# One block of attention and experts: slot table by one-hot matmuls, shared rows stored from another buffer, scores from bf16 parts

**Profile.** The page is one execution under the profiler, slowest core; times in us unless marked ns, Lnnn a source line. Parts: engine busy times, 40 slices in busy tenths (PEclk is TensorE's granted clock), DMA queues, the critical chain, the costliest instruction groups (busy, mean ns, idle before and its releaser), DMA issues.

```text
span 644.2 us, 10056 instructions
## 1 busy us (share of the span) xinstructions
PE 523.4 (81%) x2920; PEld 375.5 (58%) x2920; DVE 345.6 (54%) x581; ACT 261.6 (41%) x385; POOL 260.1 (40%) x239
## 2 busy tenths in 40 slices
PE   1988917789984998989849888999499989979971
PEld 0875615557762775567626665777366646657740
DVE  6197514364651657456627871668265625845420
ACT  1531101254442355454445742556435424545510
POOL 3005770146422443374334663434425434444310
PEclk9997957989997999999969999999779999998967
DMA  7639811365357248963494858546933384342322
GB/s 304 240 121 120 253 56 45 107 223 153 67 139 120 40 77 222 159 179 65 104 234 130 255 107 108 150 117 135 232 73 65 70 106 87 51 67 51 50 33 33
DMA packets 36604, 79.67 MB, mean 124 GB/s; under 512 B 5361, under 2 KB 16881, under 8 KB 34113
## 3 DMA queue, kind: packets, MB, share of 16 engines
q0 software_dynamic: 12992, 27.62, 24.4%
q1 hardware_dynamic: 14304, 42.17, 21.1%
q10 hardware_dynamic: 9248, 9.18, 8.8%
HBM read 54.09 MB, written 24.72 MB: 122 GB/s over the span
## 4 chain that ended last, share of the span: by engine, by line
PE 59%; issue 9%; DVE 9%; DMA 8%; ACT 5%; another core or an unknown queue 4%; ACTq 3%; DVEq 0%; SPq 0%; POOL 0%
PE psum L966 28%; PE psum L992 8%; DMA q_pack<-q_parts 6%; PE psum L1075 5%; PE psum L995 4%; PE psum L927 3%; PE psum L1085 3%; PE psum L1057 3%; PE psum L1041 3%; ACT wsplit L481 2%; PE psum L976 2%; DMA xn<-x 1%; DVE negm L799 1%; PE psum L1043 1%
## 5 line engine op out<-in xcount | busy, mean ns | idle before, releaser
L966 PE MATMUL psum<-wsplit,xgT 128*128 (+1 forms) x660 | 176.6, 418 | 2.7 <-DVE xgT L710 2.7
L387 POOL DMA_INDIRECT out<-ysb,tab x48 | 80.5, 1677 | 173.9 <-ACT ysb L514 169.0
L966 PEld LDWEIGHTS psum<-wsplit,xgT 128*128 128x128 f32 x660 | 126.8, 199 | 30.8 <-issue 2.8
L966 PE MATMUL psum<-wsplit,zT 128*128 (+1 forms) x336 | 98.9, 434 | 17.8 <-issue 11.3
L992 PE MATMUL psum<-k_pack,q_pack 48*128 48x256 f32 x256 | 67.5, 346 | 24.2 <-DMA q_pack<-q_parts 24.2
L966 PEld LDWEIGHTS psum<-wsplit,zT 128*128 128x128 f32 x336 | 65.8, 206 | 33.7 <-issue 20.8
L799 DVE TENSOR_REDUCE negm<-psum 128x4 f32<-128x512 f32 x64 | 60.1, 955 | 37.4 <-PE psum L995 36.8
L514 ACT ACTIVATE ysb<-psum,tab 128x512 f32<-128x512 f32 x48 | 32.9, 685 | 89.4 <-PE psum L966 88.3
L992 PEld LDWEIGHTS psum<-k_pack,q_pack 48*128 48x128 f32 x256 | 40.4, 197 | 48.5 <-issue 38.0
L367 POOL DMA_INDIRECT xg<-xn_rows,tab x47 | 51.7, 1099 | 41.0 <-DMA tab<-slot_table 24.3
L553 ACT ACTIVATE xn<-psum 128x1536 f32<-128x1536 f32 x32 | 46.5, 1453 | 52.6 <-PE psum L1043 47.8
(11 more groups left out here) (149 smaller groups left out, 646.3 us busy)
## 6 DMA issues: line engine op xcount, KB each, us to landing
wraw<-wexp SPq DMA_DIRECT2D x17, 1024.0 KB
wraw<-wexp SPq DMA_DIRECT2D x17, 512.0 KB
q_pack<-q_parts ACTq DMA_DIRECT2D x18, 256.0 KB
q_parts<-stage ACTq DMA_DIRECT2D x12, 256.0 KB, 2.7
xn<-x SPq DMA_DIRECT2D x4, 512.0 KB, 5.6
xn_rows<-xn SPq DMA_DIRECT2D x8, 256.0 KB, 6.6
ctxs<-x SPq DMA_DIRECT2D x8, 256.0 KB
out<-ctxs SPq DMA_DIRECT2D x8, 256.0 KB
```

The costliest lines, as they stand in the source:

```text
L387: nc.gpsimd.indirect_dma_start(out=out, out_offset=rows_of(s), in_=ysb[:, par, :], in_offset=None, compute_op=ALU.add).then_inc(y_out[par] ...
L966: last = MM(dst, lhs(a, k), split_weights(place, w, c), start=m == 0, stop=m == len(products) - 1)
```

**Timings so far.**

| what | value |
|---|---|
| median of 3 runs | 641.38 us (638.42 to 642.9) |
| profiled execution, own time | 645.91 us |
| its span | 644.2 us |
| PE busy | 523.4 us, 81% |
| PE weight load busy | 375.5 us, 58% |
| VectorE (DVE) busy | 345.6 us, 54% |
| ScalarE (ACT) busy | 261.6 us, 41% |
| GpSimd (POOL) busy | 260.1 us, 40% |
| DMA | 79.67 MB in 36604 packets, 16881 of them under 2 KB |
| chain that ended last | PE 59%, issue 9%, DVE 9%, DMA 8%, ACT 5%, unknown queue 4% |

**Computes.**

```python
x = L0_attn_x                                    # [4, 256, 512] f32
xn = _layernorm(x)
# attention: H, G, HD = 32, 8, 16; four heads share a k/v group
q, k, v = xn @ Wq, (xn @ Wkv) split by group
scores = where(causal, -inf, q @ k.T)
ctx = softmax(scores * HD ** -0.5) @ v
att = ctx @ Wo + bo
# experts: NE, TOPK = 16, 4
s = sigmoid(xn @ gate_w.T) + bias
topk_w, topk_idx = top_k(s, 4); topk_w /= sum(topk_w)
out = sum over chosen e of topk_w * ((silu(xn @ Wg[e].T) * (xn @ Wu[e].T)) @ Wd[e].T)
out += (silu(xn @ Sg.T) * (xn @ Su.T)) @ Sd.T
return x + att + out
```

**Modification.** The slot table is made on chip: VectorE builds one-hot rows and columns of each choice's slot, GpSimd multiplies the columns by token numbers and by three bf16 parts of the gates, and TensorE sums 96 small products into PSUM, from which VectorE makes the table. The shared expert's result goes to `ysb` and is stored from there. q and k are split in three bf16 parts, stored to DRAM head-contiguous and packed as six products (96 rows); maxima have two bf16 rows; scores for the maxima of the first query tile leave the second key tile out.

```diff
-QROWS = 3 * HD
+TERMS = ((0, 0), (1, 0), (2, 0), (0, 1), (1, 1), (0, 2))
+QROWS = len(TERMS) * HD
-    q_parts = nc.dram_tensor("q_parts", [QF * P, 2, T], F32, kind="Internal").ap()
-    k_parts = nc.dram_tensor("k_parts", [P, 2, NTOK], F32, kind="Internal").ap()
+    q_parts = nc.dram_tensor("q_parts", [B, 3, HD, H, T], BF16, kind="Internal").ap()
+    k_parts = nc.dram_tensor("k_parts", [3, G, HD, NTOK], BF16, kind="Internal").ap()
...
-        q_pack = sb("q_pack", [P, H // 2, T], F32R)
-        k_pack = sb("k_pack", [P, B, T], F32R)
+        q_pack = sb("q_pack", [P, H, T], BF16)
+        k_pack = sb("k_pack", [P, G, T], BF16)
...
 def pack_half(eng, half, b):
-            for row, (kpart, qpart) in enumerate(((0, 0), (1, 0), (0, 1))):
-                base = 64 * half + HD * row
-                eng.dma_start(k_pack[base:base + HD, :, :].rearrange("r c t -> r (c t)").bitcast(F32),
-                              k_parts[2 * HD * b + half * HD:2 * HD * b + (half + 1) * HD, kpart, :]).then_inc(packed[half], 16)
-                eng.dma_start(q_pack[base:base + HD, :, :].bitcast(F32),
-                              q_parts[half * T:(half + 1) * T, qpart, :].rearrange("(h r) t -> r h t", r=HD)
-                              ).then_inc(packed[half], 16)
+            heads = slice(H // 2 * half, H // 2 * (half + 1))
+            groups = slice(G // 2 * half, G // 2 * (half + 1))
+            for first, parts_ in ((0, 3), (3, 2), (5, 1)):
+                rows = slice(HD * first, HD * (first + parts_))
+                eng.dma_start(q_pack[rows, heads, :].rearrange("r h t -> r (h t)"),
+                              q_parts[b, 0:parts_, :, heads, :].rearrange("c r h t -> (c r) (h t)")).then_inc(packed[half], 16)
+            for i, (_, part) in enumerate(TERMS):
+                eng.dma_start(k_pack[HD * i:HD * (i + 1), groups, :].rearrange("r c t -> r (c t)"),
+                              k_parts[part, 2 * b + half, :, :]).then_inc(packed[half], 16)
+
+        def q_rows(b, f, part):
+            return q_parts[b, part, :, P // HD * f:P // HD * (f + 1), :].rearrange("r h t -> h r t")
... sync engine, shared stage
             for t in range(NT):
                 sp.wait_ge(shared_done, t + 1)
-                sp.dma_start(out[t * P:(t + 1) * P, :], base[:, t % 2, :]).then_inc(stored, 16)
                 if t + 2 < NT:
-                    sp.wait_ge(stored, 16 * (t + 1))
                     load_base(t + 2)
+                sp.dma_start(out[t * P:(t + 1) * P, :], ysb[:, t % 2, :]).then_inc(stored[t % 2], 16)
...
-                if t == NT - 3:
-                    sp.wait_ge(scattered, 16 * NT * TOPK)
-                    sp.dma_start(tab[:, :, :].rearrange("p s c -> p (s c)"), table).then_inc(table_back, 16)
... gpsimd
-            for j in range(NT):
-                for k in range(TOPK):
-                    nc.gpsimd.indirect_dma_start(
-                        out=table.rearrange("p (s c) -> (p s) c", c=2),
-                        out_offset=bass.IndirectOffsetOnAxis(ap=tpos_i[:, 3, j, k:k + 1], axis=0),
-                        in_=pair[:, j, k, :], in_offset=None).then_inc(scattered, 16)
-            pool.wait_ge(table_back, 16)
+            for k in range(TOPK):
+                pool.wait_ge(cols_set, k + 1)
+                for c in range(2):
+                    nc.gpsimd.tensor_tensor(col_token[:, k, :, c], at_col[:, k],
+                                            token_b[:, c, :].rearrange("p (t a) -> p t a", a=1).broadcast_to([P, NT, NCOL]),
+                                            ALU.mult).then_inc(tokens_set, 1)
+            for f in range(QF):
+                pool.wait_ge(parts_out[f], 48)
+            for k in range(TOPK):
+                for c in range(3):
+                    nc.gpsimd.tensor_tensor(col_gate3[:, k] if c == 2 else col_gate[:, k, :, c], at_col[:, k],
+                                            gate3[:, c, :, k:k + 1].broadcast_to([P, NT, NCOL]), ALU.mult).then_inc(gates_set, 1)
...
+            pool.wait_ge(tab_ready, 1)
... scalar, in a step of the sequences
-                            act.dma_start(q_parts[g * P:(g + 1) * P], stage[:, :, g, :].bitcast(F32)).then_inc(parts_out[g], 16)
+                            for c in range(3):
+                                act.dma_start(q_rows(b + 1, g, c), parts[:, c, g, :]).then_inc(parts_out[g], 16)
... vector
             def low_part(n, f, src):
                 dve.wait_ge(hi_done, n + 1)
-                V.tensor_tensor(stage[:, 1, f, :], src, stage[:, 0, f, :].bitcast(F32), ALU.subtract).then_inc(lo_done, 1)
+                if n:
+                    dve.wait_ge(lo_done, n)
+                op(V.tensor_tensor(rest, src, parts[:, 0, f, :], ALU.subtract))
+                op(V.tensor_copy(parts[:, 1, f, :], rest))
+                V.tensor_tensor(parts[:, 2, f, :], rest, parts[:, 1, f, :], ALU.subtract).then_inc(lo_done, 1)
...
+            def columns(k):
+                slots = siota[:, :].rearrange("p (a n) -> p a n", a=1).broadcast_to([P, NT, NCOL])
+                V.tensor_tensor(at_col[:, k], slots, row_col[:, 1, :, k:k + 1].broadcast_to([P, NT, NCOL]),
+                                ALU.is_equal).then_inc(cols_set, 1)
+                V.tensor_tensor(at_row[:, k], lane[:, :].rearrange("p (a n) -> p a n", a=1).broadcast_to([P, NT, P]),
+                                row_col[:, 0, :, k:k + 1].broadcast_to([P, NT, P]), ALU.is_equal).then_inc(rows_set, 1)
... maxima: one split of the negated maxima in two bf16 rows per half
+                if g % 4 == 3:
+                    dve.wait_ge(negm_done, QT * (m + 1))
+                    whole, remainder = (negm[:, g // 4, c].rearrange("p h q -> p (h q)") for c in range(MROWS))
+                    op(V.tensor_copy(negm_b[:, :], whole))
+                    V.tensor_tensor(remainder, whole, negm_b[:, :], ALU.subtract).then_inc(negm_split, 1)
... tensor
             def scores_for_max(b, m, g, lo_count=None):
                 for qt in range(QT):
-                    for pr in range(2):
-                        dst = 2 * qt + pr
-                        for r in range(2):
-                            MM(psum[:, dst, r * T:(r + 1) * T],
-                               q_pack[lo:lo + QROWS, REP * (g % 4) + 2 * pr + r, qt * P:(qt + 1) * P],
-                               k_pack[lo:lo + QROWS, g % 4, :], start=r == 0, stop=False, skip_group_check=True)
-                        last = MM(psum[:, dst, :].rearrange("p (r n) -> p r n", r=2)[:, :, qt * P:(qt + 1) * P],
-                                  ident_b[:, :], mask_b[:, :].rearrange("p (a n) -> p a n", a=1).broadcast_to([P, 2, P]),
+                    keys = (qt + 1) * P
+                    for r in range(REP):
+                        MM(psum[:, qt * (1 + r // 2), (r % (REP // (qt + 1))) * keys:(r % (REP // (qt + 1)) + 1) * keys],
+                           q_pack[0:QROWS, REP * g + r, qt * P:(qt + 1) * P], k_pack[0:QROWS, g, 0:keys],
+                           start=r % (REP // (qt + 1)) == 0, stop=False, skip_group_check=True)
+                    for half in range(qt + 1):
+                        heads = REP // (qt + 1)
+                        last = MM(psum[:, qt + half, :].rearrange("p (r n) -> p r n", r=heads)[:, :, qt * P:(qt + 1) * P],
+                                  ident_b[:, :], mask_b[:, :].rearrange("p (a n) -> p a n", a=1).broadcast_to([P, heads, P]),
                                   start=False, stop=True, skip_group_check=True)
                     last.then_inc(max_ps, 1)
...
+                if n == 3:
+                    pe.wait_ge(rows_set, TOPK)
+                    pe.wait_ge(tokens_set, 2 * TOPK)
+                    for m in range(NT * TOPK):
+                        last = MM(psum[:, PV, 0:2 * NCOL], at_row[:, m // NT, m % NT, :],
+                                  col_token[:, m // NT, m % NT].rearrange("p c n -> p (c n)"), start=m == 0,
+                                  stop=m == NT * TOPK - 1, skip_group_check=True)
+                    last.then_inc(table_ps, 1)
+                if n == 5:
+                    pe.wait_ge(tab_ready, 1)
+                    pe.wait_ge(gates_set, 3 * TOPK)
+                    for c in range(2):
+                        for m in range(NT * TOPK):
+                            src = (col_gate[:, m // NT, m % NT].rearrange("p c n -> p (c n)") if c == 0 else
+                                   col_gate3[:, m // NT, m % NT, :])
+                            last = MM(psum[:, PV, (2 + 2 * c) * NCOL:(4 + c) * NCOL], at_row[:, m // NT, m % NT, :], src,
+                                      start=False, stop=m == NT * TOPK - 1, skip_group_check=True)
+                    last.then_inc(table_ps, 1)
... scores proper: the same three matmuls, on 98 bf16 rows instead of 49 f32r rows
```

More of the change, by code:

```diff
@@ L105, in block_program @@
         ebias_sb = sb("ebias_sb", [P, NE], F32)
-        stage = sb("stage", [P, 2, QF, T], F32R)
-        q_pack = sb("q_pack", [P, H // 2, T], F32R)
```

(78 more changed lines are left out.)

82 lines of the change are left out of this document (51 added, 31 removed).

**Effect.** The kernel now needs 6.5% less time.

The changed kernel takes 600.26 us in the median of 10 runs (596.53 to 607.14), the kernel before 641.31 us in 10 runs beside it (637.59 to 649.2). The ratio is 0.9354, with a 95% interval of 0.9313 to 0.9394: 41 us less. The two profiled executions lie 48.1 us apart (spans of 596.1 and 644.2 us), so a stage read from the two traces carries a few microseconds of scatter.

What follows compares the result with a forecast made beforehand. Bounds: TensorE's columns in routed experts and attention, long stretches without compute in the shared-expert stage. 24 + 20 + 12 - 8 = 48 us, from 641 to about 593, then 590 us with shorter scores proper; 8 in 10 between 562 and 617.

Steps and rivals of the forecast that it cites:

- premise that TensorE runs almost without a gap: Long stage of routed experts and attention: TensorE runs almost without a gap, so its columns set the pace.
- A round of scores falls from 2.40 to 1.35 us: Scores for the maxima: 1.05 us less per round, 34 us in 32 rounds, 70% credited, 24 us.
- The q and k scores proper shorten a little: Scores other than those for the maxima: slightly shorter, taking the forecast from about 593 to 590 us.
- The 32 scatter issues hold the queue: Shared-expert stage: if the scatter issues hold the queue, their stalls go; some returns as one-hot building, 20 us credited.
- the two stalls of 23.4 us: Shared-expert stage: ScalarE stands 13.96 and 9.45 us on an unnamed queue.
- The strongest way to the other side: Stall from instruction traffic, VectorE limiting rounds, tripled small stores delaying four packings 6 us each; near 665 us; slower 0.04.
- That side's other two points: VectorE becomes the limit of the rounds; tripled small stores push each of the four packings 6 us later.
- Added work costs 8 us: 96 one-hot matmuls, about 4 us, and serial splitting ahead of the first packing, about 4 us.
- Rows are read in 8 KB runs instead of 1 KB: Packing: TensorE waits 24.2 us for packed q; same bytes in longer runs, half credited, 12 us.

**Why the prediction was right in time and direction, and where its terms were off.**

The prediction was 590 us, with 562 to 617 us as the range; the kernel took 600.3 us, 41 us less than before. **The main cause is the scores in bf16 parts: with that part alone the kernel took 610.6 us against 642.7 us, 32.1 us less; with the table and the store alone it took 633.2 us, 9.5 us less.** The two add up to the whole within their intervals (30 to 38 us and 5 to 17 us). The prediction's premise that TensorE runs almost without a gap in the sequences was too strong: it was busy for 426.4 of their 488.7 us before.

*"A round of scores falls from 2.40 to 1.35 us and 70% of that shows, 24 us in all."* The mechanism was right, and both sizes were off. A round fell to 1.04 us. The estimate took 0.53 ns per column from context matmuls of 49 columns that follow each other every 26 ns; the changed kernel's matmuls of 128 and 256 columns follow each other every 60 and 108 ns, which is 0.47 and 0.42 ns per column, so a matmul of 49 columns was a poor gauge for wide ones. The Trainium skill, "TensorE: Matmul & The Clock Gate", section "Wait — 56ns, not 53.3ns?", states that start-to-start never drops below about 25 ns however small the matmul is, and the trace agrees with 26 ns. The share that shows was put too high for this kernel: with every round issued twice, so that each took 1.08 us more on TensorE, the changed kernel took 616.2 us instead of 600.3, 46% of the 34.6 us in 32 rounds. By that run the rounds are worth 15.9 us, and up to 9 us more for the 0.28 us by which even a doubled round was shorter than before: an estimate of 16 to 25 us. The 24 us lie inside because the round came out shorter and the share smaller than assumed, which is luck. What hides part of the rest is what the prediction named: with less TensorE work to hide behind, the waits for other engines' results grew from the kernel before to the changed one (for VectorE's split of z from 5.5 to 9.1 us, for the expert rows that ScalarE evicts from 2.1 to 6.8 us), and with doubled rounds the first was back at 4.3 us.

Why a round got short was not asked in the prediction, which counted columns. With all 256 keys and all four masks put back, but in bf16, a round takes 1.26 us; before, twelve matmuls of the same columns took 2.40 us. So the type carries 1.14 us of the 1.36 us, and the keys left out 0.22 us. The weight loads show one side of it (line, operation, operands, count, busy us, mean ns), before and after:

```profile
L992 PEld LDWEIGHTS psum<-k_pack,q_pack 48*128 48x128 f32 x256 | 40.4, 197 | 48.5 <-issue 38.0
```

```profile
L1075 PEld LDWEIGHTS psum<-k_pack,q_pack 96*128 96x128 bf16 x256 | 20.5, 100 | 29.2 <-issue 24.4
```

Before, the twelve matmuls of a round took 0.20 us each on average, as long as one f32 load. The Trainium skill, "TensorE: Matmul & The Clock Gate", section "Weight-path perf modes — Fast Weight Load (FWL) and DoubleRow", states that the fast load is on for 128 weights of a type that is not FP32; the 100 against 197 ns go the same way. Whether the load or the f32r columns themselves set the old pace was not separated by a run, but the trace before speaks for the load:

```profile
69.67 3.02 PE L966 MATMUL psum<-wsplit,xgT 128*128 128x512 f32 x12
72.62 0.50 PE L992 MATMUL psum<-k_pack,q_pack 48*128 48x256 f32 x2
```

Twelve matmuls of twice as many columns, also f32r and each with an f32 load, start within 2.95 us, one every 0.25 us, where a round's matmuls of 256 columns came every 0.20 us; and the bf16 masks of 256 columns in the old round took as long as the rest (0.21 us from 232.51 to 232.72).

*"The q and k scores proper shorten a little", 3 us.* Three matmuls of 512 columns went from 0.92 us (149.62 to 150.54 in the trace before) to 0.65 us (157.94 to 158.59 after), 0.27 us in that step; over all 32 steps they last 23.6 us by the traces instead of 30.5. The term was there: 6.9 us of TensorE time. How much of it shows was not run; half of it, the share measured for the rounds, would be about the 3 us put down (an estimate).

*"The 32 scatter issues hold the queue and so the two stalls of 23.4 us; 20 us come back."* Right in mechanism. With the scatters left out of the kernel before (its output then lacks the routed experts' sums) it took 625.0 us instead of 642.7, 17.7 us less, and ScalarE no longer waited for an unnamed queue. Before, it waited 26.1 us for one in three waits, the two stalls among them; with the scatters kept and only the scores changed, 27.8 us. The strongest way to the other side, that instruction traffic and not the scatters stalled ScalarE, is answered to this extent: without scatters there is no stall, and between 76 and 110 us the trace before records no packet on its two instruction queues. What ScalarE waits for while they run stays open. That side's other two points did not come either: the small stores did not push the packing later (TensorE waited less for it), and VectorE, though its share of the chain grew to 17%, did not become the limit (TensorE still has 48% of it). Its sum was also off: four times 6 us and the 8 us added to 641 make 673 us, not 665.

*"Added work costs 8 us."* It cost more. The split of q and k in three parts ahead of the shared expert delays the latter by 6.6 us (47.1 to 53.7 us; 5.5 us with the scores alone, 1.0 us with the table alone), where 4 us were put down. The shared stage with the one-hot table lasts 72.5 us, with neither scatter nor one-hot work 68.3 us: 4.2 us for the table and store by these two traces. The 96 one-hot matmuls themselves kept TensorE busy for 4.0 us, as put down. By the medians the table and store cost more, 8.2 us: leaving the scatters out gave 17.7 us, and putting the table in their place 9.5 us. In the whole change the shared stage is 16.1 us shorter, 12.4 us of which the table and store alone show; the rest goes with the four shorter rounds in it: with rounds doubled the stage is 4.4 us longer again (68.8 to 73.2). Less the late begin, 9.5 us are left.

*"Rows are read in 8 KB runs instead of 1 KB, so half of the 24.2 us for packing goes."* **This step failed, though its number came close.** TensorE's wait for packed rows did fall, from 24.2 to 13.9 us; but with q laid head by head, so that it is read in runs of 512 bytes with over twice the packets on that queue, the kernel took 601.8 us and the wait was 14.6 us. The length of the runs is not the reason. The packing itself got quicker: from its first issue to TensorE's next round it took 16.5, 14.7 and 14.2 us at the three boundaries before and 12.4, 12.1 and 11.1 us after; in short runs it took 13.5, 14.6 and 10.9 us, so run length may carry a small part of that by one trace each, but neither the wait nor the kernel's time shows it. Which of the other differences is the reason (more partitions in each transfer, other bytes in the queues at that time) was not tried and stays open.

The prediction's terms come to 51 us less, and 41 us were measured. By the two kernels with one part each, the scores with their packing were put down at 24 + 12 + 3 less 4, 35 us, and gave 32.1 us; scatter and table were put down at 20 less 4, 16 us, and gave 9.5 us. So most of the miss lies with the table's own cost, as far as that kernel's interval of 5 to 17 us allows a statement, and the scores came out near by a round that was shorter, a share that was smaller and a packing credit that was earned in another way.

**What to carry to other kernels.**

When narrow f32 matmuls, each with a weight load of its own, are replaced by bf16 parts stacked on the contraction rows, compare the time from one matmul to the next before counting columns: here the type alone took twelve matmuls of the same columns from 2.40 to 1.26 us. Credit only part of TensorE time removed from a stage that looks full: about half of it showed here, in part because the other engines' results were no longer hidden. And look at which engines stand still while a stream of small indirect DMAs runs: 32 of them cost 17.7 us, although GpSimd, which issues them, has 0% of the chain that ended last.

**What the hardware showed that was not expected.**

- While the 32 scatters run, ScalarE stands still for 26.1 us in three waits in the kernel before, and for 27.8 us in four in the kernel with only the scores changed, on a queue that the trace does not name; its inputs were ready (the matmul for the operation that starts at 90.20 us had started at 76.68 us). VectorE has such a wait there too (8.7 and 3.7 us). The six kernels without scatters show none of it.
- Packing with 16,080 packets instead of 7,440 on its queue, for the same 8.39 MB, cost nothing measurable in time: 601.8 against 600.3 us, with overlapping intervals, although the packets took 7.5% instead of 6.1% of the 16 DMA engines' time.
- Issuing is not free on ScalarE's own queue: at the first boundary of the sequences the changed kernel's six small loads of k took 4.62 us to issue, and ScalarE's next operation waited 5.76 us:

```profile
174.04 1.61 ACTq L250 DMA_DIRECT2D q_pack<-q_parts  x3
175.68 4.62 ACTq L253 DMA_DIRECT2D k_pack<-k_parts  x6
180.41 1.45 ACT L591 ACTIVATE xn<-psum 128x1536 f32<-128x1536 f32 x1 [5.76 <-issue]
```
